# One broadcast of a tile's rows into SBUF becomes two half-sized broadcasts with a semaphore each

**Trace summary.** The page is one execution under the profiler, slowest core; times in us unless marked ns, Lnnn a source line. Parts: engine busy times, 40 slices in busy tenths (PEclk is TensorE's granted clock), DMA queues, the critical chain, the costliest instruction groups (busy, mean ns, idle before and its releaser), DMA issues. The chain is left out here.

```text
span 1830.9 us, 41952 instructions
## 1 busy us (share of the span) xinstructions
PE 1669.5 (91%) x16332; PEld 1309.3 (72%) x16332; DVE 1149.2 (63%) x2897; ACT 890.1 (49%) x1584; POOL 558.9 (31%) x468
## 2 busy tenths in 40 slices
PE   7999999999999899499998998767799999999998
PEld 6888888888888678277665766323477777787777
DVE  1024443434444377422488989899698879999994
ACT  4433333233333344255676776553665546566663
POOL 2234333424424340380187877653100000000000
PEclk9999999999999999799999999989999999999999
DMA  2000000000100210442353644731212111212120
GB/s 97 20 1 27 12 13 26 22 4 26 26 0 26 65 53 1 163 107 85 108 172 111 181 148 131 217 120 62 93 49 95 48 48 60 95 49 95 61 95 25
DMA packets 74803, 129.98 MB, mean 71 GB/s; under 512 B 13536, under 2 KB 40288, under 8 KB 72424
## 3 DMA queue, kind: packets, MB, share of 16 engines
q1 hardware_dynamic: 73548, 126.09, 21.9%
q10 hardware_dynamic: 1116, 1.98, 0.3%
HBM read 125.28 MB, written 2.77 MB: 70 GB/s over the span
## 5 line engine op out<-in xcount | busy, mean ns | idle before, releaser
L564 POOL TENSOR_TENSOR g_sb_squares_sum<-g_sb_squares_sum,at_sb_qT 128x512 f32<-128x512 f32 x64 | 81.7, 1276 | 310.3 <-ACT at_sb_qT L495 310.3
L1622 POOL TENSOR_TENSOR mo_sb_bx<-mo_sb_dtx,mo_sb_bs 128x1024 f32<-128x1024 f32 x64 | 152.3, 2380 | 79.0 <-DVE mo_ps_a L1820 57.9
L2267 ACT ACTIVATE re_sb_z<-re_ps_misc 128x512 bf16<-128x512 f32 x192 | 107.4, 594 | 127.2 <-PE re_ps_misc L2071 82.5
L1812 DVE TENSOR_TENSOR mo_ps_h<-mo_ps_h,mo_sb_gate 128x512 f32<-128x512 f32 x100 | 69.5, 696 | 114.9 <-ACT mo_ps_h L1658 114.9
L1820 DVE TENSOR_TENSOR_SCAN mo_ps_a<-mo_ps_a,mo_sb_bx 128x512 f32<-128x512 f32 x104 | 123.1, 1217 | 6.0 <-ACT mo_ps_a L1739 5.0
L526 DVE COPY at_sb_state<-at_ps_state_sum 128x128 f32<-128x128 f32 x64 | 18.5, 289 | 168.9 <-PE at_ps_state_sum L440 168.9
L2159 PE MATMUL re_ps_out<-re_sb_up,re_sb_W 128*128 128x256 f32 x512 | 122.0, 383 | 0.9 <-ACT re_sb_W L2252 0.9
L2159 PEld LDWEIGHTS re_ps_out<-re_sb_up,re_sb_W 128*128 128x128 f32 x512 | 96.3, 192 | 18.4 <-issue 3.9
L535 DVE SCALAR_TENSOR_TENSOR g_sb_gated<-at_ps_out,at_sb_nw,g_sb_gated 128x512 f32 x64 | 48.0, 751 | 94.3 <-ACT at_sb_qT L495 94.3
L1671 ACT ACTIVATE mo_sb_gatedL<-mo_ps_h 128x512 fp32r<-128x512 f32 x100 | 59.9, 599 | 87.8 <-PE mo_ps_h L1484 87.2
L495 ACT ACTIVATE at_sb_qT<-at_ps_out 128x512 f32<-128x512 f32 x64 | 38.2, 597 | 127.4 <-PE at_ps_out L456 127.4
(11 more groups left out here) (286 smaller groups left out, 4713.9 us busy)
## 6 DMA issues: line engine op xcount, KB each, us to landing
re_sb_b_all<-re_b SPq DMA_DIRECT2D x16, 2048.0 KB, 8.4
mo_sb_bs<-mo_bc SPq DMA_DIRECT2D x64, 256.0 KB, 3.8
mo_sb_cs<-mo_bc SPq DMA_DIRECT2D x64, 256.0 KB, 3.5
mo_sb_gate<-mo_gates SPq DMA_DIRECT2D x36, 256.0 KB, 3.8
mo_sb_w<-in_w_dram SPq DMA_DIRECT2D x10, 640.0 KB, 9.2
at_sb_w<-in_qkv_w_dram SPq DMA_DIRECT2D x18, 256.0 KB, 3.1
mo_sb_gate<-mo_gates SPq DMA_DIRECT2D x20, 192.0 KB, 3.3
mo_sb_gate<-mo_gates SPq DMA_DIRECT2D x16, 224.0 KB, 3.2
```

The source lines that it names most:

```text
L564: nc.gpsimd.tensor_tensor(part, part, qT[n][:, :], ALU.add).then_inc(summed, 1)
L1622: nc.gpsimd.tensor_tensor(bx[l % 2][:, :, :], dtx[:, :, :], bs[l % NS][:, :].unsqueeze(1).broadcast_to([P, KD, BLK]), ALU.mult).then_inc(b ...
L2267: nc.scalar.activation(z[:, n, :, 4 * j:4 * j + 4, :], misc[j % 2][:, :].rearrange("p (r a t) -> p a r t", r=4, a=2), ACT.Copy).then_inc(S ...
```

**Starting point.**

| what | value |
|---|---|
| time, median of 3 runs | 1847.03 us (1841.43 to 1851.47) |
| the profiled execution's own time | 1832.75 us |
| its span, first to last instruction | 1830.9 us |
| PE (TensorE) busy in the span | 1669.5 us (91%) |
| DVE (VectorE) busy in the span | 1149.2 us (63%) |
| mean granted TensorE clock | 0.979 of full speed |
| stretch 1306 to 1831 us (the retrieval's tiles): PE, DVE busy | 485.00 us, 452.29 us of 525 us |

**Task.**

```python
h = silu(x @ W_up.T + b_up) @ W_down.T + b_down          # 1024 wide, then 128
q = (h @ W_q.T).reshape(b, t, 2, 8, 64)                  # two halves, 8 heads
scores, idx = top_k(q . keys, 8)                         # 45 keys in each half
sc, pk = top_k(sx[..., :, None] + sy[..., None, :], 8)   # 8 of the 64 pairs
indices = take(ix * 45 + iy, pk)                         # 64 experts for a token
z = silu((h . down_embed[indices]) * softmax(sc))
out = sum(z * up_embed[indices])
x = layernorm(x + out)
```

**Patch.** The broadcast of tile T is issued as two transfers of 1 MB, one for each half of the tile's columns, with a semaphore each (`b_half`). The first waits for two of the four quarters of the last tile's marks, the second for all four. `marks(T)` waits for the first half ahead of quarter 0 and for the second ahead of quarter 2. The semaphores of the early weight loads become one, `private_loaded`: the first key product now waits for all six loads (queries, keys, up, down and the two biases) where it waited for two, and the first up product no longer has a wait of its own.

```diff
-                 "b_stored b_spread is_b_ready ...
+                 "b_stored is_b_ready ...
+        self.b_half = [s.sem(f"b_half{c}") for c in range(2)]
-        self.keys_loaded, self.up_loaded = s.sem("keys_loaded"), s.sem("up_loaded")
+        self.private_loaded = s.sem("private_loaded")
...
         sp.wait_ge(self.S["b_stored"], (T + 1) * 32)
-        self.after(sp, "is_b_ready", T * QUARTERS)
-        sp.dma_start(self.b_all[:, :, :].rearrange("p t k -> p (t k)"), self.b_dram[T % 2].partition_broadcast(P)
-                     ).then_inc(self.S["b_spread"], 16)
+        for c in range(2):
+            self.after(sp, "is_b_ready", (T - 1) * QUARTERS + 2 * c + 2)
+            of = slice(c * HALF_TWIN, (c + 1) * HALF_TWIN)
+            sp.dma_start(self.b_all[:, of, :].rearrange("p t k -> p (t k)"),
+                         self.b_dram[T % 2][c * HALF_TWIN * P:(c + 1) * HALF_TWIN * P].partition_broadcast(P)
+                         ).then_inc(self.b_half[c], 16)
...
         if job[0] == "keys":
-            pe.wait_ge(self.keys_loaded, 2 * 16)
+            pe.wait_ge(self.private_loaded, 6 * 16)
...
         if job[0] == "up":
-            if block == 0 and m == 0:
-                pe.wait_ge(self.up_loaded, 4 * 16)
...
                 def marks(T):
-                    after(dve, "b_spread", (T + 1) * 16)
                     after(dve, "gathered", T * QUARTERS)
                     for q in range(QUARTERS):
                         of = slice(q * QT, (q + 1) * QT)
+                        if q % 2 == 0:
+                            dve.wait_ge(R.b_half[q // 2], (T + 1) * 16)
                         nc.vector.tensor_scalar(is_b[:, of, :], b_all[:, of, :], own[:, 0:1], None, ALU.is_equal
                                                 ).then_inc(S["is_b_ready"], 1)
```

More of the change, by code:

```diff
@@ L1064, in __init__ @@
         names = ("sim_product sim_ready sim_read soft_in soft_ready split_ready w_ready turned turned_ready "
-                 "b_stored b_spread is_b_ready of_b_ready of_a_ready z_filled z_ready gathered masked_ready "
+                 "b_stored is_b_ready of_b_ready of_a_ready z_filled z_ready gathered masked_ready "
                  "zs_ready c_ready spread_ready scattered W_ready pull selected lift flipped up_product up_ready "
@@ L1082, in load @@
             for to, of in ((self.wq[:, :, :], D["w_q"]), (self.keys[:, :, :], D["keys"])):
-                sp.dma_start(to, of).then_inc(self.keys_loaded, 16)
+                sp.dma_start(to, of).then_inc(self.private_loaded, 16)
         if what == "up":
             for to, of in ((self.wu[:, :, :], D["w_up"].rearrange("(k p) c -> p k c", p=P)), (self.bu[:, :], D["b_up"])):
-                sp.dma_start(to, of).then_inc(self.up_loaded, 16)
+                sp.dma_start(to, of).then_inc(self.private_loaded, 16)
         if what == "down":
             for to, of in ((self.wd[:, :, :], D["w_down"].rearrange("(m p) r -> p m r", p=P)), (self.bd[:, :], D["b_down"])):
-                sp.dma_start(to, of).then_inc(self.up_loaded, 16)
+                sp.dma_start(to, of).then_inc(self.private_loaded, 16)
         if what == "tables":
```

**Estimate beforehand.** The prediction took TensorE, busy 485 of 525 us in the retrieval's tiles, to bound the kernel. The split broadcast gains 0 and the merged wait costs at most half a microsecond, so no change: 1847 us, between 1838 and 1856.

**After the run.** About level: a run takes 0.34% more time than it did.

| what | before | changed |
|---|---|---|
| median of 20 runs | 1845.59 us (1835.25 to 1852.85) | 1851.82 us (1844.16 to 1858.54) |
| ratio to before | 1 | 1.0034, 95% interval 1.0018 to 1.0050 |
| span of the profiled execution | 1830.9 us | 1842.3 us |
| first marks to the end of the span | 524.6 us | 533.1 us |

The changed kernel is slower by 0.34%: 6 us, by the interval between 3 and 9. The last row of the table is the span less the start of the first marks (1306.3 and 1309.2 us); of the 11.4 us by which the two spans differ, 8.5 lie in the retrieval's tiles. In the tiles TensorE's granted clock was at its lower level, 1.2 GHz, for 12.6 us before and 11.3 us changed, so those 8.5 us are not the clock's. The other 2.9 us come ahead of the tiles.

A forecast was written before the change was run, and what follows sets the result against it.

The forecast's parts named there:

- The broadcast ends no wait of its reader: Retrieval's tiles: the broadcast lands by 1563.7 us, its reader, the next marks, begins at 1584.59; some 21 us slack, gain 0.
- A transfer which nobody waits for: SyncE's queue waits for the marks, 2.5 us per tile, ahead of the broadcast; starting about 1.4 us sooner changes nothing.
- The merged wait of the loads: First key product now also waits for the down bias, landing up to 1160.2 us: 0.2 us, at most half a microsecond.
- The strongest way to be slower: First half's writes double VectorE's last two quarters, 0.75 us each, 1.5 us in 15 tiles: about 1869 us; slower, chance 0.08.

**Why the prediction of no change was wrong.**

**The main cause.** The changed kernel is slower by 6 us of 1846 (ratio 1.0034). The first half of the broadcast, issued 1.1 to 1.3 us ahead of the marks' end in 12 of 15 tiles, gets in front of pieces of TensorE's program that used to go ahead of the transfer, and TensorE stands still in the gather until they come. In tile 10 the gather before ran through; changed, it stops for 2.99 us with 3 of its 192 matmuls left. TensorE's timeline, before and changed:

```profile
1646.10 4.68 PE L2118 MATMUL re_ps_wheel<-re_sb_is_b,re_sb_z 128*32 128x128 bf16 x192
```

```profile
1651.32 4.54 PE L2120 MATMUL re_ps_wheel<-re_sb_is_b,re_sb_z 128*32 128x128 bf16 x189
...
1658.85 0.29 PE L2120 MATMUL re_ps_wheel<-re_sb_is_b,re_sb_z 128*32 128x128 bf16 x3 [2.99 <-issue]
```

The DMA view tells what it stood for. Queue q1 is the broadcast, q8 is of the kind "instruction": over the whole program 93 packets and 1.52 MB, 16 KB each. Before, in 1647.9 to 1648.1 us, with the broadcast issued at 1647.93 and its first packet to begin at 1648.89:

```profile
q8 instruction: 1, 0.02, 37.7%
```

Changed, first half issued at 1651.79, in 1652.9 to 1656.4 and then in 1656.4 to 1658.9 us:

```profile
q1 hardware_dynamic: 146, 1.08, 74.8%
```

```profile
q1 hardware_dynamic: 110, 0.85, 81.8%
q8 instruction: 1, 0.02, 2.3%
```

Before, the piece begins 1.9 us behind the gather's start (1648.02 less 1646.10). Changed, none of the 146 packets of the first stretch is an instruction packet: the piece begins 5.2 us behind the gather's start (1656.53 less 1651.32), behind the first megabyte, and TensorE goes on 2.3 us later. When it would have come undisturbed, the kernel shows whose one transfer was held until the select products were done, well behind the gather: the row of its gather, and the DMA view of 1646.4 to 1646.6 us.

```profile
1644.60 4.63 PE L2119 MATMUL re_ps_wheel<-re_sb_is_b,re_sb_z 128*32 128x128 bf16 x192
```

```profile
q8 instruction: 1, 0.02, 31.7%
```

The piece began 1.9 us behind the gather's start there as well, so the broadcast held it back by 3.3 us. In tile 13 the same happens: 4.3 us behind the start for 1.9, and a stop of 2.3 us. In two profiles of the changed kernel both tiles stall: 3.0 and 2.3 us, and 2.6 and 2.2 us. In six profiles of kernels that issue nothing that early (before, the merged semaphore alone, two halves without the early start twice, half the advance, eight transfers) neither tile stalls for more than 0.43 us. All such stalls of the retrieval together went from 15.0 to 22.2 us, 4.8 of the 7.2 us more in these two tiles, and the median rose by 6 us. With both halves held until all marks were read, two transfers still, the ratio was 0.9994 and, a second time, 1.0014, so it is the early start that costs and not the second transfer. With the first half half as early (0.6 us) the ratio was 1.0001: its first packet then began 2.1 us behind the gather's start in tile 10, just behind the piece.

That q8's packets are TensorE's program is inferred from the kind's name and from the order of events: in these two tiles TensorE went on 2.2 to 2.6 us behind the packet's start in all four traces with the early first half.

The Trainium skill says in "Runtime: NRT & Kernel Launch", section "Instruction fetch mechanics", that an engine's program is refilled in 16 KiB blocks over a DMA queue of its own, at a cost that is "mostly hidden". The trace agrees on the 16 KB and shows a queue of the kind "instruction"; what wasn't hidden were stalls of 15.0 us before the change, some 10 of which went with the broadcast cut to 32 KB, and 22.2 us with it.

**The broadcast ends no wait of its reader: right.** The forecast gave the next marks some 21 us of slack behind the landing, and no gain. No engine waits for the broadcast after the change either, and with the one transfer of the kernel before held until the select products are done the kernel got faster (0.9915), which it couldn't if a reader had waited.

**"A transfer which nobody waits for" costs nothing wherever it lies: the step that failed.** The forecast priced the earlier start by who reads the data. It left out who else uses the DMA engines at that moment. What the runs showed in its place: the earlier transfer made TensorE's own program late, and the stops for it grew from 15.0 to 22.2 us. The first sum stood in the trace of the kernel before: TensorE's rows of "issue", idle time that no engine and no semaphore ended, added up to 15.0 us in the retrieval, two thirds of them in the gather, and the broadcast was in flight there. With the broadcast of the kernel before cut from 2 MB to 32 KB behind tile 0 these stalls fell to 4.8 us and the ratio to 0.9939.

**The merged wait of the loads: right as far as it shows.** It was given at most half a microsecond. The key products began right behind the product ahead of them, and with the merged semaphore alone the ratio was 0.9998 (0.9977 to 1.0018), an interval of 4 us to either side, too wide to tell half a microsecond from none.

**The strongest way to be slower: the wrong mechanism.** Writes that double the time of the marks were to cost some 22 us. A mark took 748 ns before and after.

**The sizes.** 1851.82 us lay within the range, and 0.34% within the half per cent that the forecast gave a chance of 0.85; but the interval of 1.0018 to 1.0050 excludes "no change". In a second measurement the changed kernel came to 1.0074 (1.0046 to 1.0101), 11 us. The size of the loss is known no better than that, 3 to 19 us by the two intervals; that the forecast's half per cent held the first time and not the second was luck, since its ground, a transfer without cost, was wrong.

**What stays open.** The size of the loss hangs on where the boundaries of the pieces fall, and this was only half shown. With 64 instructions put ahead of the gathers the stall moved by 64 instructions, but it stayed in both tiles, 1.55 and 3.08 us, where it was expected to go; the kernel before and the changed one, both shifted, measured 1.0000 and 1.0007, too near to each other for the times to tell whether the early start costs there. In one profile of each the tiles take 526.6 and 530.6 us, 4.0 us apart where the unshifted pair is 8.5 apart: the loss looks smaller and not gone, but two profiles don't decide it. In tile 10 the shifted piece began only 0.14 us sooner and was still behind the early half's first packet; why the one of tile 13 was caught, and when a piece is asked for, the traces don't show.

**What to carry to other kernels.**

A large transfer with slack ahead of its reader can still have a price: it can delay what else goes over the DMA engines, here the program itself. Read the waits that ended by "issue" in the stretch where a transfer is in flight before calling it free. And use the slack the other way round: held until the stretch that runs through most instructions was over, the same single broadcast made this kernel faster, 0.9915 (0.9891 to 0.9939) with one wait changed.

**What the runs showed of the hardware.**

A piece of program that comes due while a large transfer is in flight can be held back for most of that transfer. In the kernel before, in tile 5, the DMA view has only the broadcast in 1479.9 to 1485.9 us, and the piece behind it, in 1485.9 to 1488.3:

```profile
q1 hardware_dynamic: 125, 2.05, 89.0%
```

```profile
q1 hardware_dynamic: 19, 0.05, 6.4%
q8 instruction: 1, 0.02, 2.9%
```

The gather there stopped for 3.36 us and went on at 1488.32. The piece began 5.3 us behind the gather's start; with the broadcast held until the select products were done it began 1.8 us behind it. Issued as eight transfers of 256 KB, the broadcast let the piece in at 4.2 us, with 599 of its packets ahead of the piece and 553 behind, and the gather stopped for 2.29 us. Whether a piece waits for its turn or for all the bytes queued ahead of it isn't shown, since the trace doesn't tell when it was asked for.

A transfer's first packet began 0.94 to 1.51 us behind its issue on SyncE's queue, in most tiles 0.95 to 0.98; in tile 10 of the kernel before a piece that began 0.09 us behind the issue went ahead of the whole transfer.

The Trainium skill says in "DMA: Bandwidth & Descriptors", section "Queues, rings and completion order", that each DMA engine takes turns between its queues, packet by packet. If one of the eight transfers counts as a packet or more on each engine, a piece would have slipped in behind one of them and, by an estimate from that rule, most of the 15 us would have gone; the runs show 14.0 us of stalls and a ratio of 1.0007 (0.9984 to 1.0029). What that page calls a packet may be more than one of the profile's, so the rule isn't refuted, but no gain came of it here.
